# Gate projections between the state reads of a gated linear recurrence

**Profile.** The page is one execution under the profiler, slowest core; times in us unless marked ns, Lnnn a source line. Parts: engine busy times, 40 slices in busy tenths (PEclk is TensorE's granted clock), DMA queues, the critical chain, the costliest instruction groups (busy, mean ns, idle before and its releaser), DMA issues. The chain is left out here.

```text
span 4390.9 us, 71805 instructions
## 1 busy us (share of the span) xinstructions
PE 3690.7 (84%) x24772; PEld 2616.0 (60%) x24772; DVE 2446.1 (56%) x4626; ACT 1940.7 (44%) x3961; POOL 1734.9 (40%) x1911
## 2 busy tenths in 40 slices
PE   4888888888888888888899689798987797878887
PEld 2777777777777777777788354545453543435353
DVE  4566666666665666665555655545452636454362
ACT  4555555455555555554444343434341524334241
POOL 1556555565555565555122422323230504132140
PEclk8777877778877788777899889899998898988988
DMA  4001000000000000000322301010002000000000
GB/s 153 18 28 28 28 28 26 4 28 28 28 28 28 28 28 28 28 15 23 134 97 98 94 1 20 1 20 1 10 1 72 11 1 30 1 30 1 20 1 15
DMA packets 127494, 138.14 MB, mean 31 GB/s; under 512 B 76929, under 2 KB 106769, under 8 KB 120593
## 3 DMA queue, kind: packets, MB, share of 16 engines
q1 hardware_dynamic: 127120, 133.29, 10.0%
HBM read 92.10 MB, written 41.17 MB: 30 GB/s over the span
## 5 line engine op out<-in xcount | busy, mean ns | idle before, releaser
L1523 PE MATMUL f_mm<-f_wqkv,f_X 128*128 128x512 f32 x768 | 361.9, 617 | 95.0 <-ACT f_qk_all L1742 46.0
L1626 PE MATMUL f_mm<-f_cen,f_w 128*128 128x512 f32 x768 | 351.5, 618 | 30.8 <-ACT f_cen L1807 21.5
L1891 POOL TENSOR_TENSOR f_PR<-f_PR,f_rinv 128x1024 f32<-128x1024 f32 (+1 forms) x128 | 214.9, 1679 | 307.1 <-DVE f_rinv L1977 305.9
L858 DVE SCALAR_TENSOR_TENSOR r_conv<-r_p,r_cw,r_conv 128x256 f32<-128x256 f32 x612 | 286.1, 481 | 56.1 <-ACT r_conv L625 41.4
L1523 PEld LDWEIGHTS f_mm<-f_wqkv,f_X 128*128 128x128 f32 x768 | 142.4, 196 | 282.1 <-issue 186.6
L1626 PEld LDWEIGHTS f_mm<-f_cen,f_w 128*128 128x128 f32 x768 | 150.7, 198 | 234.7 <-issue 199.6
L1784 ACT ACTIVATE f_PR<-f_sim,f_nmax 128x256 f32<-128x256 f32 (+1 forms) x512 | 221.8, 445 | 145.3 <-DVE f_nmax L1959 128.4
L768 POOL TENSOR_TENSOR r_XO<-r_XO,r_V 128x256 f32<-128x256 f32 x96 | 66.8, 723 | 550.3 <-DVE r_XO L869 550.3
L1867 POOL TENSOR_TENSOR f_qk_all<-f_qk_all,f_sqr_rot 128x1024 f32<-128x1024 f32 x64 | 150.2, 2348 | 335.2 <-DVE f_sqr_rot L1933 335.2
L453 PE MATMUL r_t<-r_id,r_W 128*128 128x128 f32 x1024 | 156.4, 301 | 120.8 <-POOL r_W L774 79.3
L1882 POOL TENSOR_TENSOR f_X<-f_x_next,f_X 128x1024 f32<-128x1024 f32 x16 | 30.3, 1895 | 541.1 <-SPq L1684 309.1
(11 more groups left out here) (217 smaller groups left out, 9277.7 us busy)
## 6 DMA issues: line engine op xcount, KB each, us to landing
g_o_in<-o_d SPq DMA_DIRECT2D x18, 1024.0 KB, 5.9
r_bt<-beta_d SPq DMA_DIRECT2D x17, 1024.0 KB, 6.5
o_d<-r_V SPq DMA_DIRECT2D x16, 1024.0 KB, 4.5
r_KQ<-betak_d SPq DMA_DIRECT2D x34, 256.0 KB, 5.1
r_xn_w<-xn_d SPq DMA_DIRECT2D x18, 256.0 KB, 5.8
g_xn_in<-xn_d SPq DMA_DIRECT2D x18, 256.0 KB, 2.8
x_d<-g_x SPq DMA_DIRECT2D x17, 256.0 KB, 3.5
xf_d<-g_xf SPq DMA_DIRECT2D x17, 256.0 KB, 2.1
```

The costliest lines, as they stand in the source:

```text
L858: ins = dve.scalar_tensor_tensor(out=conv[:, s, :, :], in0=src[:, :, tap:tap + WT], scalar=c_w[:, cc, tap:tap + 1], in1=conv[:, s, :, :], ...
L1523: m = pe.matmul(b.ps[:, :], X[:, u, k, off:off + P], w_qkv[:, k, kind * INNER:(kind + 1) * INNER], start=(k == 0), stop=(k == KC - 1))
L1626: m = pe.matmul(b.ps[:, :], w_1[:, k, col:col + P], cen[:, u, k, :], start=(k == 0), stop=(k == KC - 1))
L1891: pool.tensor_tensor(pr, pr, ri, ALU.mult).then_inc(s["scaled"], 1)
```

**Starting point.**

| | before |
|---|---|
| time, median of 3 (lowest to highest) | 4396.19 us (4390.76 to 4399.71) |
| the profiled execution: its own time, its span | 4392.73 us, 4390.9 us |
| mean granted TensorE clock | 0.852 |
| busy: PE, DVE, ACT, POOL | 84%, 56%, 44%, 40% |
| gate tiles projected in a chunk | 3 where m = 0, 5 where m = 1 |

**Task.**

```python
q, k, v = (silu(causal_conv(x @ W.T)) for W in (Wq, Wk, Wv))      # 4 taps
a = sigmoid(x @ Wa.T + ba).reshape(b, t, H, DV)                   # the gates
beta = sigmoid(x @ Wb.T + bb)
def step(S, ins):
    q_t, k_t, v_t, a_t, b_t = ins
    err = einsum('bhk,bhkv->bhv', k_t, S) - v_t
    S = a_t[:, :, None, :] * S - b_t[:, :, None, None] * k_t[..., None] * err[:, :, None, :]
    return S, einsum('bhk,bhkv->bhv', q_t, S)
...
for l in range(2):
    x = layer(x, ...)
```

**Change tried.** The gate tiles leave the slots, which now hold 3, 3, 3, 3, 2 and 2 tiles. Each chunk projects four gate tiles at its end, one ahead of each of the last four state reads, of a window whose gates are needed two to three chunks later; the first twelve are made ahead of the fill. The first four state reads go to `G_PS`, the last four to the second half of `X_PS` and `T_PS`. The projections of a chunk no longer wait for the scaled reads, and the waits on them are finer (`xs_used` counts 3 a chunk). `pool_decays` waits for `gate_used`.

```diff
-    RAW, CONV, GATE = "raw", "conv", "gate"
-    SLOT = ((("a", 0, GATE), ("q", 0, RAW), ("k", 0, CONV), ("k", 1, CONV)),
-            (("a", 1, GATE), ("q", 1, RAW), ("k", 2, CONV), ("k", 3, CONV)),
-            (("a", 2, GATE), ("v", 0, RAW), ("q", 2, CONV), ("q", 3, CONV)),
-            (("a", 3, GATE), ("v", 5, RAW), ("v", 1, CONV), ("v", 2, CONV)),
-            (("a", 4, GATE), ("a", 5, GATE), ("v", 3, CONV), ("v", 4, CONV)),
-            (("a", 6, GATE), ("a", 7, GATE), ("v", 6, CONV), ("v", 7, CONV)))
+    RAW, CONV = "raw", "conv"
+    SLOT = ((("q", 0, RAW, 0), ("k", 0, CONV, 1), ("k", 1, CONV, 0)),
+            (("q", 1, RAW, 0), ("k", 2, CONV, 1), ("k", 3, CONV, 0)),
+            (("v", 0, RAW, 0), ("q", 2, CONV, 1), ("q", 3, CONV, 0)),
+            (("v", 5, RAW, 0), ("v", 1, CONV, 1), ("v", 2, CONV, 0)),
+            (("v", 3, CONV, 0), ("v", 4, CONV, 1)),
+            (("v", 6, CONV, 0), ("v", 7, CONV, 1)))
     TILES = [tile for slot in SLOT for tile in slot]
+    SLOT_AT = [sum(len(slot) for slot in SLOT[:n]) for n in range(len(SLOT) + 1)]
...
-        XS_PS = ((P_PS[0][:, :], P_PS[1][:, :]), (G_PS[:, 0, :], G_PS[:, 1, :]))
+        XS_PS = ((G_PS[:, 0, :], G_PS[:, 1, :]), (flat(1), T_PS[1][:, :]))
...
+        def gate_count(at, k):
+            return at.n(4, k) + 8
+
+        def gate_window(at):
+            return At(at.it, (at.q + 3) // 2 * MCH)
+
+        def pe_gate(pe, at, g):
+            to = gate_window(at)
+            if g == 0:
+                pe.wait_ge(xn_in[to.par], (to.it + to.q // (2 * MCH)) * 16 + 16)
+            if g >= 2:
+                pe.wait_ge(gate_used, gate_count(at, g - 1))
+            n = 4 * (1 - at.q % 2) + g
+            for k in range(KC):
+                mm = pe.matmul(P_PS[g % 2][:, 0:TW], w_a[:, k, n * P:(n + 1) * P], xn_w[:, to.par, k, :, HALO:],
+                               start=(k == 0), stop=(k == KC - 1))
+            mm.then_inc(gate_done, 1)
+
+        def pe_project(pe, at, slot, first=False):
             par = at.par
-            for i in range(4 * slot, 4 * slot + 4):
-                kind, n, mode = TILES[i]
-                w_sb = {"q": w_q, "k": w_k, "v": w_v, "a": w_a}[kind]
+            for i in range(SLOT_AT[slot], SLOT_AT[slot + 1]):
+                kind, n, mode, bank = TILES[i]
+                w_sb = {"q": w_q, "k": w_k, "v": w_v}[kind]
                 if i == 0:
                     pe.wait_ge(xn_in[par], (at.it + at.q // (2 * MCH)) * 16 + 16)
                     pe.wait_ge(halo_done, at.w(1, 1))
-                if i >= 2 and TILES[i - 2][2] == CONV:
-                    pe.wait_ge(conv_done, at.w(NCONV, CONV_OF[i - 2] + 1))
+                same = [o for o in range(0 if first else SLOT_AT[3 * (slot // 3)], i) if TILES[o][3] == bank]
+                if not same:
+                    pe.wait_ge(gate_used, gate_count(At(0, -1) if first else At(at.it, at.q - MCH - 1 + slot // 3), 3 + bank))
+                elif TILES[same[-1]][2] == CONV:
+                    pe.wait_ge(conv_done, at.w(NCONV, CONV_OF[same[-1]] + 1))
                 else:
-                    pe.wait_ge(proj_used, at.w(NT, i - 1))
-                lo, hi = {"q": (0, TH - 1), "k": (1, TH), "v": (1, TH), "a": (HALO, TH)}[kind]
+                    pe.wait_ge(proj_used, at.w(NT, same[-1] + 1))
+                lo = {"q": 0, "k": 1, "v": 1}[kind]
                 for k in range(KC):
-                    mm = pe.matmul(P_PS[i % 2][:, 0:B * (hi - lo)], w_sb[:, k, n * P:(n + 1) * P], xn_w[:, par, k, :, lo:hi],
+                    mm = pe.matmul(P_PS[bank][:, 0:B * (TH - 1)], w_sb[:, k, n * P:(n + 1) * P], xn_w[:, par, k, :, lo:lo + TH - 1],
                                    start=(k == 0), stop=(k == KC - 1))
                 mm.then_inc(proj_done, 1)
...
                 if j == 0 and half == 0:
                     pe.wait_ge(s_act, at.n(6, 6, back=1))
                 elif j == 0:
-                    pe.wait_ge(s_dve, at.n(2, 1, back=1))
+                    pe.wait_ge(xs_used, at.n(3, 2))
...
                 pe.wait_ge(cross_ready, at.n(1, 1))
-                pe.wait_ge(s_dve, at.n(2, 2, back=1))
+                pe.wait_ge(xs_used, at.n(3, 3))
...
             if b4 == 0 and r == 0:
                 pe.wait_ge(kb_ready, nxt.w(1, 1))
                 pe.wait_ge(act_done, nxt.w(NCONV, Q_DONE))
-            if b4 == 0 and r == 1:
+            if b4 == 0 and r == 0:
                 pe.wait_ge(c_copied, nxt.n(4, 2))
-            if b4 == 0:
-                pe.wait_ge(s_act, at.n(6, 2 * r + 2))
+                pe.wait_ge(s_act, at.n(6, 4))
+            elif b4 == 0:
+                pe.wait_ge(kt_copied, nxt.n(2, 2))
+                pe.wait_ge(gram_copied, nxt.n(1, 1))
+                pe.wait_ge(s_dve, at.n(2, 2))
             copied_s(pe, at, 4 * r + b4)
...
             slot = 3 * at.m
-            pe.wait_ge(xs_used, at.n(2, 1))
             pe_project(pe, nwin, slot)
-            pe.wait_ge(xs_used, at.n(2, 2))
+            pe.wait_ge(xs_used, at.n(3, 1))
             pe_gq(pe, at, 2)
             pe_turn_w(pe, at, 0)
             pe_cross(pe, at, 1)
...
             pe_state_read(pe, at, 0, 3)
             for b4 in range(4):
+                if b4 < 2:
+                    pe.wait_ge(s_act, at.n(6, b4 + 1))
+                pe_gate(pe, at, b4)
                 pe_state_read(pe, at, 1, b4)
...
+        def act_gate(act, at, g):
+            to = gate_window(at)
+            n = 4 * (1 - at.q % 2) + g
+            act.wait_ge(gate_done, gate_count(at, g + 1))
+            nc.scalar.activation(Aw[:, to.par, n % 2, n // 2 * B:(n // 2 + 1) * B, :],
+                                 P_PS[g % 2][:, 0:TW].rearrange("p (b t) -> p b t", b=B), ACT.Sigmoid,
+                                 bias=b_a[:, n:n + 1]).then_inc(gate_used, 1)
...
             for f in range(6):
                 act_state(act, at, f)
+            for g in range(4):
+                act_gate(act, at, g)
             act_silu(act, nwin, group + 3)
...
             par, t0, cp = at.par, at.t0, at.cp
-            pool.wait_ge(proj_used, at.w(NT, NT))
+            pool.wait_ge(gate_used, gate_count(At(at.it, at.q - at.m - MCH), 4))
...
-        def dve_scale_reads(dve, own, at, r, lo, hi, out):
-            ins = None
-            for hh in range(2):
-                ps = XS_PS[r][hh].rearrange("p (c k t) -> p k c t", c=16, k=2)[:, :, :, lo:hi]
-                n0 = hh * NC_ + 16 * r
-                d = dec_c[:, at.cp, n0:n0 + 16, lo:hi].rearrange("p (o c) t -> p o c t", o=1).to_broadcast([P, 2, 16, hi - lo])
-                ins = dve.tensor_tensor(out[:, :, n0:n0 + 16, lo:hi], ps, d, ALU.mult)
-                if lo == 0 or hh == 0:
-                    own.later(ins)
-            return ins
+        def dve_scale_reads(dve, own, at, r, hh, lo, hi, out):
+            ps = XS_PS[r][hh].rearrange("p (c k t) -> p k c t", c=16, k=2)[:, :, :, lo:hi]
+            n0 = hh * NC_ + 16 * r
+            d = dec_c[:, at.cp, n0:n0 + 16, lo:hi].rearrange("p (o c) t -> p o c t", o=1).to_broadcast([P, 2, 16, hi - lo])
+            return dve.tensor_tensor(out[:, :, n0:n0 + 16, lo:hi], ps, d, ALU.mult)
 
         def dve_start(dve, own, at):
             dve.wait_ge(s_act, at.n(6, 5, back=1))
             dve.wait_ge(xs_done, at.n(2, 1))
             dve.wait_ge(dec_ready, at.n(1, 1))
-            dve_scale_reads(dve, own, at, 0, 0, ST, X_PS[0])
-            dve_scale_reads(dve, own, at, 0, ST, CT, XO).then_inc(xs_used, 1)
+            for hh in range(2):
+                own.later(dve_scale_reads(dve, own, at, 0, hh, 0, ST, X_PS[0]))
+            own.later(dve_scale_reads(dve, own, at, 0, 0, ST, CT, XO))
+            dve_scale_reads(dve, own, at, 0, 1, ST, CT, XO).then_inc(xs_used, 1)
             dve.wait_ge(xs_done, at.n(2, 2))
-            dve_scale_reads(dve, own, at, 1, 0, ST, X_PS[0])
+            for hh in range(2):
+                own.later(dve_scale_reads(dve, own, at, 1, hh, 0, ST, X_PS[0]))
             own.settle()
...
+                for q in (-3, -2, -1):
+                    for g in range(4):
+                        if q > -3 and g < 2:
+                            pe.wait_ge(gate_used, gate_count(At(0, q - 1), g + 3))
+                        pe_gate(pe, At(0, q), g)
                 for slot in range(6):
-                    pe_project(pe, FILL, slot)
+                    pe_project(pe, FILL, slot, first=True)
+                pe.wait_ge(conv_done, FILL.w(NCONV, NCONV))
```

More of the change, by code:

```diff
@@ L323, in recurrence @@
                              "c_copied", "o_copied", "s_act", "halo_done"))
-        dt_copied = sem("dt_copied")
+        dt_copied, gate_done, gate_used = sem("dt_copied"), sem("gate_done"), sem("gate_used")
         prod_ready, kb_ready, v_ready, cross_ready, dec_ready, c_ready, w_decayed, v_added = (sem(n) for n in (
@@ L398, in _ @@
                 dve.memset(xn_w[:, 0, :, :, 0:HALO], 0.0).then_inc(zeroed, 1)
```

(32 more changed lines are left out.)

**Effect.** New time over old: 1.0485, so slower.

| | before | after |
|---|---|---|
| time, median of 4 runs on one chip | 4393.48 us (4389.44 to 4399.71) | 4606.90 us (4604.82 to 4610.50) |
| ratio to before, 95% interval | 1 | 1.0485 [1.0467, 1.0503] |
| the profiled execution: span, mean granted clock | 4390.9 us, 0.852 | 4603.2 us, 0.803 |
| PE busy | 84% | 85% |

The account below looks back on a forecast made before the run. It took TensorE alone to bound each chunk's end, at clock 0.50. Per chunk 3.7 - 4.7 = -1.0 us, -32 in all; the fill pays 5 us and ScalarE's later silu some 6: about -21, or 4375 us, range 4320 to 4480.

Parts of the forecast that it names:

- The end of a chunk is bound by TensorE alone: End of each chunk: updates and state reads run without a gap at clock 0.50, the last 64 reads in 7.02 us.
- Dense gate tiles between the reads raise the clock part of the way: Last state reads of a chunk: four added tiles partly raise the clock, reads get cheaper, the stretch grows by 2.5 us.
- the forecast's own strongest way to the other side: Mixed stretch at a chunk's end: clock stays low, each chunk pays 7.3 + 1.2 - 4.7 = 3.8 us, about 4520 us.
- The reads in other banks wait 1.2 us for two state copies: First state reads of a chunk: they wait for the copies of the third and fourth state blocks, 1.2 us more.
- One projection less per slot, and gates that come earlier, give back 4.7 us a chunk: Turns of W: first gives back 1.4 us, second 1.7, last 2.8 or 0.4 by chunk kind; 4.7 on average.

**Why the kernel became slower, and where the prediction failed.**

The main cause: the change put four gate tiles, one ahead of each of the last four state reads, into the one stretch of a chunk that TensorE alone bounds, and there tiles and reads ran at half clock to the last. From the last update to the last read it took 18.97 us in place of 10.38, 8.59 us more in each of 32 chunks. With the tiles left out and everything else of the change in place, the interval was 10.38 us again and the kernel took 4340 us, against 4607 with them and 4392 before. With the same tiles put into the wait for the last turn, where they took 3.9 us at full clock in every second chunk and 5.2 to 5.6 us in the others, it took 4206.

The forecast was 4375 us, slightly faster, in a range up to 4480; it was 4607. By its steps:

- **The end of a chunk is bound by TensorE alone, so what is added there is paid in full.** Right: all of the tiles' time appeared in the chunk's length.
- **Dense gate tiles between the reads raise the clock part of the way and make the reads cheaper too, so the stretch grows by 2.5 us.** This is the step that failed: it grew by 8.59 us. The granted clock was 0.50 in each of the four stretches of 3.9 us that mix them, each half dense tile and half small reads, with TensorE busy for all of it; the tiles took 2.07 us each to the last. The forecast had taken its sign from the projections behind the reads, where the clock does rise, but those are four tiles in a row, and the first of them, a gate tile, still took 2.07 us. The 2.5 us were a guess between the prices at either clock, which no row sized. With the four tiles in one piece ahead of the same reads the clock did rise, towards the end of the tiles, the reads (64 records) took 3.6 us in place of 7.0, and the kernel took 4388 us, 219 us less than with the tiles spread out. So placing the tiles one by one, and not in one piece, accounts for the whole loss against before. A clock that stays low was the forecast's own strongest way to the other side, with 4520 us.
- **The reads in other banks wait 1.2 us for two state copies.** Right: 1.26 us idle ahead of the first read, and 6.50 us from updates to first read where it was 5.17.
- **One projection less per slot, and gates that come earlier, give back 4.7 us a chunk (5.9 where m = 1, 3.5 where m = 0).** The sign was right and the size too large: it was 3.5 (4.4 and 2.6). Between its four writes of W a chunk gained 2.99 us. The last turn, 3.4 us behind W in every second chunk, came 1.33 us behind it, a gain of 2.1; but in the other chunks it had come 0.25 us behind W and now came 1.33 behind it too, since W was ready earlier and GpSimd's decay of it was not. Where m = 1 the slot ahead of the third turn, two tiles long now, left TensorE waiting 2.2 us for W, and the clock fell to 0.50 in that turn: the cross product behind it took 3.67 us in place of 2.00, and the interval from the third W to the fourth stayed at 10.2 us, where m = 0 chunks came down to 8.3. And in the chunk at the head of the loop body, one in four, the interval from the first W to the second stayed as it was (12.51 us, before 12.53, medians), as the projections waited 2.69 us for ScalarE.
- **Not in the forecast:** with TensorE idle for 2.87 us ahead of the last turn, before 1.78, m = 0 chunks too entered their updates at the low clock (the turn took 1.94 us, before 1.06 in 14 of 16), about 0.8 us in each of these, 0.4 on average.

The terms as measured add up: 8.59 + 1.33 + 0.4 - 3.5 = 6.8 us a chunk, some 218 us in 32, against 213. Against the forecast's own 4520 us for a low clock, 1.3 us a chunk are missing in the price of the tiles (8.6, not 7.3: a tile with 16 reads behind it took 3.85 us from start to start, where before a tile took 1.86 and 16 reads 1.76, each among its own kind), 1.2 in what is given back, 0.4 in the turns, and 0.1 in the wait for the copies.

The Trainium skill, on its page "TensorE: Matmul & The Clock Gate" (Part 1: The HAM clock gate), says that the throttled clock is the default and that activity of the engine releases it, and in "HAM oscillation — how this bites in real kernels" it names idle gaps of TensorE as what brings the throttle back. The trace agrees on the gaps: in the changed kernel the clock fell in or just behind a wait of TensorE, of 2.87 us ahead of the last turn where m = 0, of 2.22 us ahead of the third where m = 1. It does not bear out that an engine kept busy is released: TensorE was busy for 100% of the four mixed stretches (15.5 us), and for 100% of 20 us of updates and reads of before, at a granted clock of 0.50 in both.

**What to carry to other kernels.**

Busy time does not tell where TensorE's clock will be: look at the granted clock of the very stretch, and price what you add there at that level until a run shows otherwise. If large matmuls must share a stretch with many small ones, try the large ones in one piece and ahead of the small ones: here that took 9.9 us for both, where one by one they took 15.4 at half clock throughout. Better still, try them where the engine waits for others anyway: here that took them mostly off the path and kept the clock up for the small matmuls behind. And look at what a shorter job leaves: a wait of 2.2 us that the change opened ahead of the third turn brought the clock down early.

**What the runs showed of the hardware.**

- The granted clock was 0.50 for more than 15 us in which TensorE was never idle, half of them spent on matmuls of 128 rows and 256 columns. The same matmuls and reads, in two blocks in place of eight, had 0.58 in the first and 1.00 in the second (0.56 to 0.74, and 1.00 in all but one, over 31 chunks).
- The kernel that did less on TensorE (no gate tiles in the loop, 4340 us) was slower than the one that did them in its wait for the last turn (4206 us): the last turn took 1.97 us against 1.09, the first 32 reads 3.63 against 1.98.
- After a wait of 2.87 us the clock was down: 1.00 in the window up to 1252.5, 0.50 in the turn at 1255.4. After 1.78 us, in before, the same turn ran at full clock in 14 of 16 chunks and at 0.50 in the other two, so the length of the wait alone does not settle it.
- The same 16 records of a cross product took 2.00 us at 1.00 and 3.67 at 0.50, and 64 reads 3.6 and 7.0: small f32 matmuls too took nearly twice as long at the lower level.
